# A step's products of the route, moved from ahead of both pairs of scores to between them

## The chip, the cores and the metric

The kernel runs on one core of a Trainium2 chip. The metric is device time in microseconds (us) from the start to the end of one execution. Engines: TensorE (PE in the rows; its weight loads are PEld), VectorE (DVE), ScalarE (ACT), GpSimd (POOL) and SyncE (SP), which issues most DMAs.

## The reference

One transformer layer for 4096 tokens of width 256: attention with 16 heads of 16 columns, a causal mask in the direction of later keys, and a linear bias by distance (ALiBi), then a mixture of 64 experts with a shared one. Cut to what matters:

```python
x = x + attention(layernorm(x), W_qkv, W_out)      # 16 heads, softmax over keys k >= q
y = layernorm(x)
scores = sigmoid(y @ gate_weight.T)                # 64 experts in 8 groups
# the best 4 groups by the sum of their two best, then the best 8 experts: topk_idx, topk_w
# each expert takes at most 256 tokens, in the order of tokens
h = silu(xe @ w1.T) * (xe @ w3.T);  ye = h @ w2.T  # per expert
shared = (silu(y @ shared_gate.T) * (y @ shared_up.T)) @ shared_down.T
x = x + sum over chosen experts of weight * ye + shared
```

## The kernel before

The program has four stages, one after the other: `project` (queries, keys, values), `attend_and_route`, `experts` and `add_up`. The change lies in the second, which begins near 150 us and whose main loop ends near 1939 us of the profiled span.

**Blocks, units, steps.** The 4096 queries are 8 blocks of 512. A block has four units, one for each group of four heads, 32 units in all. A unit of block b has 4 x (8 - b) steps, one for 128 keys: 32 steps in block 0, 28 in block 1, 4 in block 7. In each step TensorE makes two pairs of scores, keys by queries, one pair for two heads (`score_pair`, L918). ScalarE takes the exponential of each pair, 128x1024 (`exps`, L1099). Then TensorE multiplies the values with the four heads' exponentials into the bank `mix` (`mix_columns`, L934). From the fifth step of a unit on this is done in two halves of 256 columns: the first half (`start_mix`) stands between the two pairs of scores of the next step, the second (`end_mix`) behind them. Both halves need both exponentials of their step.

**Tiles.** The softmax needs the maximum of each query's row before its exponentials. So, beside each step, TensorE makes scores of the next unit the other way round, queries by keys, mostly four tiles of 128x512 per step (`score_tile`, L895), into a ring of three banks; VectorE takes each tile's maximum (`max_tile`, L1260; with the diagonal L1251). A tile may be written when the tile three before has been taken. When a unit's last tile is done, VectorE splits the maxima in two parts (`split_top`).

**The route beside it.** While block b is attended, the output of block b - 1 goes through its projection, the second norm, the router and the shared expert. TensorE's part of that are 14 products per block: `heads` (2), `proj` (2), `turn` (2), `logits` (1), `gate` (4), `count` (1), `out` (2). They are written into a bank of `pair`, in turn with the scores: there are two such banks, and each user waits until ScalarE has taken the user before last (`claim`, L885; `pair_users`, L278, numbers the users). ScalarE takes each product (`take`, L1122): one copy of 128x512, for a gate a tanh and a copy (L1139, L1140). VectorE's part are 48 portions ("ticks") of small operations (`route`, L1321). POOL adds residuals, stores and scatters rows; it gets x for the next block only behind the first scatters (`load_x`, L1195).

**Who comes when.** The order is fixed when the program is built. A step has four quarters, and VectorE takes one tile in each (`tile_parts`, L260). `tick_places` (L205) spreads VectorE's 48 portions evenly over the quarters of a block, and puts a product into the step where the portion of its own number falls (`filling`). A portion that reads a product (`FILLED_FOR`, L202) must stand at least two quarters behind the start of the product's step:

```python
        if t in FILLED_FOR:
            at = max(at, 4 * filling[FILLED_FOR[t]] + 2)
```

In a step TensorE does: two tiles; the extras (`extras_at`, L268: the turned mix of the unit before, the next unit's maxima, and the products); the first pair of scores; the first half of the last step's mix; two tiles; the second pair of scores; the second half of the mix. ScalarE takes the extras, then the two exponentials.

Of the kernel before, what the change touches and what calls it, by code (L numbers as in the profile page):

```python
# [154 lines left out]
def n_steps(u):  # L155
    return TB * n_chunks(u)
# [45 lines left out]
FILLED_FOR = {5: 2, 6: 3, 20: 19, 24: 21, 28: 25, 32: 29, 36: 33, 44: 41}  # L202


def tick_places(b):  # L205

    steps = HG * n_steps(HG * (b + 1))
    quarters, filling = [], {}
    for t in range(TICKS):
        at = 4 * FIRST_STEP + t * (4 * (steps - FIRST_STEP) - 8) // TICKS  # L210
        last = quarters[-1] if quarters else at
        at = max(at, last)
        if t in FILLED_FOR:
            at = max(at, 4 * filling[FILLED_FOR[t]] + 2)
        if fills_at(b, t):
            filling[t] = max(-(-(last - 1) // 4), at // 4)
        quarters.append(at)
    assert quarters[-1] < 4 * steps
    return quarters, filling
# [14 lines left out]
def fills_in(u, i):  # L234

    qb = block_of(u)
    if qb < 1:
        return []
    at = u % HG * n_steps(u) + i
    return [f for t, step in PLACES[qb - 1][1].items() if step == at for f in fills_at(qb - 1, t)]  # L240
# [27 lines left out]
def extras_at(u, i):  # L268

    out = []  # L270
    if u and i == TURN_STEP:
        out.append(("turned", u - 1))
    if u + 1 < UNITS and i == n_steps(u) - AHEAD + 1:
        out.append(("top", u + 1))
    return out + fills_in(u, i)


def pair_users():  # L278

    users = [("top", 0)]  # L280
    for u in range(UNITS):
        for i in range(n_steps(u)):
            users += extras_at(u, i) + [("scores", u, i, 0), ("scores", u, i, 1)]
    users.append(("turned", UNITS - 1))
    for tick in range(TICKS_LAST):
        users += fills_at(NB - 1, tick)
    return users
# [315 lines left out]
def attend_and_route(nc, scope, sb, sem, x, w_out, e_bias, q_rows_d, k_rows_d, c_masks, c_diagonal, c_eye, c_before, c_tri,  # L603
# [7 lines left out]
    top = sb(scope, "top", [P, TB, HJ])  # L611
# [114 lines left out]
    users = pair_users()  # L726
# [57 lines left out]
    with nc.Block() as block:  # L784
# [90 lines left out]
        def _(pe):  # L875
# [22 lines left out]
            def score_tile(v, t):  # L898
                r, n, j, hidden = mixed_tile_of(t)
                if t == 0:  # L900
                    queries_loaded(v)
                if t % (TB * HJ) == 0:
                    chunk_loaded(v, r)
                if tile_place(v, t) >= RING:
                    pe.wait_ge(tiles_maxed, n_tiles(0) + tile_place(v, t) - RING + 1)
                tile_scores(v, tile_bank(v, t), r, n, j, hidden).then_inc(tile_filled, 1)
# [138 lines left out]
            for t in range(0, n_tiles(0), 2):  # L1045
                r, n, j, hidden = tile_of(t)
# [17 lines left out]
            for u in range(UNITS):  # L1064
                for i in range(n_steps(u)):
                    parts = parts_at[u, i]
                    for tile in parts[0] + parts[1]:
                        score_tile(*tile)
                    for extra in extras[u, i]:
                        if extra[0] == "turned":  # L1070
                            turn_mix(extra[1])
                        elif extra[0] == "top":
                            top_rows(extra[1])
                        else:
                            fill(*extra)
                    score_pair(u, i, 0)
                    step_before = (u, i - 1) if i else (u - 1, n_steps(u - 1) - 1)
                    if step_before[0] >= 0 and mix_in_two(step_before[1]):
                        start_mix(*step_before)
                    for tile in parts[2] + parts[3]:  # L1080
                        score_tile(*tile)
                    score_pair(u, i, 1)
                    if step_before[0] >= 0:
                        end_mix(*step_before)
# [7 lines left out]
        def _(act):  # L1092
            def exps(u, i, l):
                n = step_width(i)
                filled_by_pe(act, ("scores", u, i, l))
                if l == 0 and steps_before[u] + i + 1 > PROBS:

                    act.wait_ge(pv_done, steps_before[u] + i + 1 - PROBS)
                nc.scalar.activation(probs[:, i % PROBS, 2 * l:2 * l + 2, 0:n],  # L1099
                                     pair_of(("scores", u, i, l))[:, :, 0:n], ACT.Exp).then_inc(pair_taken, 1)  # L1100
# [46 lines left out]
            for u in range(UNITS):  # L1147
                for i in range(n_steps(u)):
                    for extra in extras[u, i]:
                        if extra[0] == "top":  # L1150
                            copy_top(extra[1])
                        elif extra[0] == "turned":
                            take_turned(extra[1])
                        else:
                            take(*extra)
                    if u and i == 1:
                        take_mix(u - 1)
                    exps(u, i, 0)
                    exps(u, i, 1)
            take_mix(UNITS - 1)  # L1160
            take_turned(UNITS - 1)
# [565 lines left out]
```

## Time and profile before

| | us |
|---|---|
| median of 3 runs | 2355.82 (2351.68 to 2359.37) |
| the profiled execution's own time | 2354.43 |
| its span, first to last instruction | 2352.7 |
| TensorE busy | 2077.4 (88%) |
| VectorE busy | 1694.3 (72%) |
| ScalarE busy | 1314.6 (56%) |
| GpSimd busy | 601.5 (26%) |
| mean granted clock of TensorE | 0.934 |

The busy time is an average over four stages with different limits. The loop of the change runs from 208 to 1939 us; there are no products of the route in block 0, which ends at 552 us. Ends of matmuls are modelled, so starts are compared.

### The profile page before, as it was taken

How to read it: one execution, taken by the hardware profiler on the slowest of the kernel's cores; microseconds unless marked ns; L12 is line 12 of the kernel's file. 1: busy time of each engine (PE TensorE's matmuls, PEld its weight loads, DVE VectorE, ACT ScalarE, POOL GpSimd, SP SyncE). 2: the span in 40 equal slices, each digit the busy share in tenths (PEclk: the TensorE clock that was granted, in tenths of full speed). 3: DMA queues.
4: the chain of work that ended last, by engine and by line, in shares of the span. 5: the costliest groups of instructions: out<-in, count | busy, mean ns of one | idle time of the engine just before them, and what ended most of it. 6: DMA issues, size and time to landing. Idle time of an engine off the chain costs nothing. (4 is left out here: it accounts for less than half of the span.)

```text
span 2352.7 us, 43479 instructions
## 1 busy us (share of the span) xinstructions
PE 2077.4 (88%) x16414; PEld 1033.9 (44%) x16414; DVE 1694.3 (72%) x3908; ACT 1314.6 (56%) x1640; POOL 601.5 (26%) x587
## 2 busy tenths in 40 slices
PE   6958999999999999999999999999999984387880
PEld 4513344344444444444444444444445553366670
DVE  3578999988999878988888888878877754122221
ACT  2201777777777776766766666666665641122330
POOL 2400111112000023000330033005023346566782
PEclk9955999999999999999999999999999987699995
DMA  6853344445222234222322232223231106299987
GB/s 211 319 119 93 117 144 137 133 148 164 69 59 68 71 99 123 67 59 70 103 71 60 66 93 72 55 76 92 59 94 46 49 17 233 76 221 218 183 149 238
DMA packets 212910, 266.89 MB, mean 113 GB/s; under 512 B 38146, under 2 KB 135084, under 8 KB 212688
## 3 DMA queue, kind: packets, MB, share of 16 engines
q1 hardware_dynamic: 171584, 200.36, 29.6%
q0 software_dynamic: 39440, 59.06, 10.8%
q10 hardware_dynamic: 1680, 4.72, 0.5%
q8 instruction: 130, 2.13, 0.4%
q14 instruction: 76, 0.62, 0.1%
HBM read 177.19 MB, written 119.72 MB: 126 GB/s over the span
## 5 line engine op out<-in xcount | busy, mean ns | idle before, releaser
L1099 ACT ACTIVATE probs<-pair 128x1024 f32<-128x1024 f32 (+3 forms) x1152 | 1095.0, 955 | 314.1 <-PE pair L918 230.0
L1260 DVE TENSOR_REDUCE maxima<-ring 128x1 f32<-128x512 f32 x1680 | 1062.1, 684 | 147.9 <-PE ring L895 144.5
L934 PE MATMUL mix<-probs,vals 128*32 128x256 f32 (+3 forms) x8192 | 676.9, 402 | 0.6 <-ACT probs L1099 0.4
L895 PE MATMUL ring<-keys,queries 50*128 50x512 f32 (+3 forms) x2176 | 648.6, 483 | 28.9 <-DVE maxima L1260 14.6
L918 PE MATMUL pair<-queries,keys 58*128 58x512 f32 (+3 forms) x2304 | 560.5, 410 | 7.6 <-ACT gate_up L1140 4.0
L895 PEld LDWEIGHTS ring<-keys,queries 50*128 50x128 f32 x2176 | 265.4, 186 | 516.6 <-DVE maxima L1260 313.2
L1251 DVE CUSTOM_DVE_ANT_0 ring<-ring,diagonal 128x512 f32<-128x512 f32 x496 | 234.6, 513 | 97.5 <-PE ring L895 96.2
L934 PEld LDWEIGHTS mix<-probs,vals 128*32 128x32 f32 x8192 | 163.2, 108 | 310.2 <-issue 208.9
L1210 POOL DMA_INDIRECT slots<-rows,index x256 | 251.2, 981 | 163.0 <-DVE index L1463 88.1
L918 PEld LDWEIGHTS pair<-queries,keys 58*128 58x128 f32 x2304 | 260.4, 189 | 58.8 <-issue 34.2
L1658 POOL DMA_INDIRECT acc<-ye,slot_n x128 | 197.3, 1542 | 87.3 <-ACT ye L1616 61.0
L1224 POOL TENSOR_TENSOR total_in<-total,chosen 128x64 f32<-128x64 f32 x8 | 3.0, 376 | 837.4 <-DVE chosen L1426 837.4
L1631 DVE COPY slot_t<-pair 128x512 f32<-128x512 f32 x64 | 44.3, 692 | 122.0 <-PE pair L1566 122.0
L1578 PE MATMUL pair<-slot_t,weights 128*128 128x256 f32 x512 | 128.4, 396 | 0.0
L1185 POOL DMA_DIRECT2D slots<-empty x64 | 34.8, 543 | 330.0 <-PE pair L918 246.0
L1566 PE MATMUL pair<-ident,slot_n 128*128 128x128 f32 x256 | 42.3, 289 | 85.7 <-DMA slot_n<-slots 85.4
L1616 ACT ACTIVATE ye<-ring,slot_n 128x256 f32<-128x256 f32 x128 | 53.7, 471 | 87.4 <-DMA acc<-ye,slot_n 77.6
L1578 PEld LDWEIGHTS pair<-slot_t,weights 128*128 128x128 f32 x512 | 97.0, 200 | 11.7
L1638 DVE TENSOR_TENSOR xhid<-pair,xsilu 128x256 f32<-128x256 f32 x64 | 27.2, 425 | 102.3 <-ACT xsilu L1608 102.3
L1107 ACT COPY top_out<-pair 8x512 f32<-8x512 f32 x32 | 18.4, 576 | 126.1 <-PE pair L970 126.1
L895 PE MATMUL pair<-keys,queries 50*128 50x512 f32 (+3 forms) x128 | 49.0, 767 | 39.1 <-DVE maxima L1492 18.7
L1608 ACT ACTIVATE xsilu<-pair 128x256 f32<-128x256 f32 x64 | 24.6, 384 | 100.0 <-PE pair L1578 99.9
(154 smaller groups left out, 1581.8 us busy)
## 6 DMA issues: line engine op xcount, KB each, us to landing
keys<-qk_parts SPq DMA_DIRECT2D x864, 64.0 KB
vals<-v_padded SPq DMA_DIRECT2D x144, 256.0 KB, 2.9
weights<-in_experts SPq DMA_DIRECT2D x64, 384.0 KB, 6.7
slots<-empty POOLq DMA_DIRECT2D x64, 324.0 KB, 2.8
slot_n<-slots SPq DMA_DIRECT2D x64, 324.0 KB, 3.6
qk_parts<-parts SPq DMA_DIRECT2D x32, 512.0 KB, 2.9
queries<-qk_parts SPq DMA_DIRECT2D x192, 64.0 KB
v_padded<-vpad SPq DMA_DIRECT2D x8, 1024.0 KB, 5.0
```

The costliest lines, as they stand in the source:

```text
L895: return nc.tensor.matmul(into[:, 0:QB - hidden], queries[rows, u % QUERIES_KEPT, l, n * P:(n + 1) * P], keys[rows, (chunks_before[u] + r) ...
L918: last = nc.tensor.matmul(into[:, a, 0:n], keys[rows, at, l, k % TB * P:(k % TB + 1) * P], queries[rows, u % QUERIES_KEPT, l, 0:n], start= ...
L934: last = nc.tensor.matmul(mix[VW * j:VW * (j + 1), first:end], vals[:, at, k % TB, VW * j:VW * (j + 1)], probs[:, i % PROBS, j, first:end] ...
L1099: nc.scalar.activation(probs[:, i % PROBS, 2 * l:2 * l + 2, 0:n], pair_of(("scores", u, i, l))[:, :, 0:n], ACT.Exp).then_inc(pair_taken, 1)
L1210: nc.gpsimd.indirect_dma_start(slots_d, bass.IndirectOffsetOnAxis(ap=index8[:, n, k:k + 1], axis=0), rows[:, b % 2, n, :], None, bounds_ch ...
L1251: return nc.vector.tensor_tensor_reduce(scores, scores, diagonal[:, 0:width], 1.0, LOWEST, ALU.add, ALU.max, maxima[:, n, j:j + 1, 0])
L1260: nc.vector.tensor_reduce(maxima[:, n, j:j + 1, r], tile_bank(v, t)[:, 0:QB - hidden], AX.X, ALU.max).then_inc(tiles_maxed, 1)
L1566: last = nc.tensor.transpose(pair[e % 2][:, 0, c * CAP + s * P:c * CAP + (s + 1) * P], slot_n[:, e % LOADS, s, c * P:(c + 1) * P], ident[:])
L1578: last = nc.tensor.matmul(pair[e % 2][:, 1, k * CAP:(k + 1) * CAP], weights[:, e % W_KEPT, first:first + FE], slot_t[:, e % 2, c, :], star ...
L1616: nc.scalar.activation(ye[:, e % 4, s, :], ring[:, e % 2, s * D:(s + 1) * D], ACT.Copy, scale=slot_n[:, e % LOADS, s, W_COL + e:W_COL + e ...
L1631: nc.vector.tensor_copy(slot_t[:, e % 2].rearrange("p c s -> p (c s)"), pair[e % 2][:, 0, :]).then_inc(slot_copied, 1)
L1658: nc.gpsimd.indirect_dma_start(acc_d[a], bass.IndirectOffsetOnAxis(ap=slot_n[:, e % LOADS, s, ID_COL:ID_COL + 1].bitcast(I32), axis=0), ye ...
```

## The change

The products no longer stand among the extras ahead of the first pair of scores. TensorE makes them between the two pairs, behind the first half of the mix and the second two tiles; ScalarE takes them between the two exponentials; `pair_users` numbers them so. VectorE's portions that read a product must now stand four quarters behind the start of the product's step instead of two.

```diff
@@ tick_places
         if t in FILLED_FOR:
-            at = max(at, 4 * filling[FILLED_FOR[t]] + 2)
+            at = max(at, 4 * filling[FILLED_FOR[t]] + 4)
@@ extras_at
-    return out + fills_in(u, i)
+    return out
@@ pair_users
-            users += extras_at(u, i) + [("scores", u, i, 0), ("scores", u, i, 1)]
+            users += extras_at(u, i) + [("scores", u, i, 0)] + fills_in(u, i) + [("scores", u, i, 1)]
@@ TensorE's loop
                     for extra in extras[u, i]:
                         if extra[0] == "turned":
                             turn_mix(extra[1])
-                        elif extra[0] == "top":
+                        else:
                             top_rows(extra[1])
-                        else:
-                            fill(*extra)
                     score_pair(u, i, 0)
...
                     for tile in parts[2] + parts[3]:
                         score_tile(*tile)
+                    for b, kind, n in fills_in(u, i):
+                        fill(b, kind, n)
                     score_pair(u, i, 1)
@@ ScalarE's loop
                     for extra in extras[u, i]:
                         if extra[0] == "top":
                             copy_top(extra[1])
-                        elif extra[0] == "turned":
+                        else:
                             take_turned(extra[1])
-                        else:
-                            take(*extra)
                     if u and i == 1:
                         take_mix(u - 1)
                     exps(u, i, 0)
+                    for b, kind, n in fills_in(u, i):
+                        take(b, kind, n)
                     exps(u, i, 1)
```

What it moves, first on TensorE, around the last gate of block 1 (unit 6, step 20; L985 with `sg_t` and `su_t` is the product). Before:

```order
L918 MATMUL pair<-queries,keys 128x512 x2
L934 MATMUL mix<-probs,vals 32x256 x4
L895 MATMUL ring<-keys,queries 128x512 x2
L985 MATMUL pair<-turned_t,sg_t 128x256 x2
L985 MATMUL pair<-turned_t,su_t 128x256 x2
L918 MATMUL pair<-queries,keys 128x512 x2
L934 MATMUL mix<-probs,vals 32x256 x4
L895 MATMUL ring<-keys,queries 128x512 x2
```

And with the change:

```order
L895 MATMUL ring<-keys,queries 128x512 x2
L918 MATMUL pair<-queries,keys 128x512 x2
L934 MATMUL mix<-probs,vals 32x256 x4
L895 MATMUL ring<-keys,queries 128x512 x2
L985 MATMUL pair<-turned_t,sg_t 128x256 x2
L985 MATMUL pair<-turned_t,su_t 128x256 x2
L918 MATMUL pair<-queries,keys 128x512 x2
L934 MATMUL mix<-probs,vals 32x256 x4
```

The rows around the product read alike, but the pair of tiles ahead of it is now the second of the step, and the scores behind it are the second pair. On ScalarE at the same place, before:

```order
L1140 COPY gate_up<-pair 128x512
L1099 ACTIVATE probs<-pair 128x1024 x16
L1139 ACTIVATE gate_tanh<-pair 128x256
L1140 COPY gate_up<-pair 128x512
L1099 ACTIVATE probs<-pair 128x1024 x10
```

And with the change:

```order
L1140 COPY gate_up<-pair 128x512
L1099 ACTIVATE probs<-pair 128x1024 x16
L1139 ACTIVATE gate_tanh<-pair 128x256
L1140 COPY gate_up<-pair 128x512
L1099 ACTIVATE probs<-pair 128x1024 x9
```

The tanh and the copy come one exponential later: nine instead of ten of them follow up to the end of the unit. On VectorE the two programs differ in two places only. This is all of it: portion 20 of the route of block 5, done in block 6 (L1368), moves behind a tile's maximum (L1251), and a normalization in block 7 (L1283) comes ahead of two gates:

```order
 L1251 ISA ring,maxima<-ring,diagonal 128x256
 L1251 ISA maxima 128x1
+L1251 ISA ring,maxima<-ring,diagonal 128x512
+L1251 ISA maxima 128x1
 L1368 TENSOR_SCALAR e_logit<-e_logit 128x256
-L1251 ISA ring,maxima<-ring,diagonal 128x512
-L1251 ISA maxima 128x1
 L1251 ISA ring,maxima<-ring,diagonal 128x128
 L1251 ISA maxima 128x1
...
 L1317 TENSOR_TENSOR lo<-lo_a,lo_b 128x64
 L1279 RECIPROCAL inv_sum<-heads 128x16
+L1283 TENSOR_TENSOR attended<-heads,inv_sum 128x4x64
 L1471 SCALAR_TENSOR_TENSOR silu<-gate_tanh,gate_up 128x256
 L1474 SCALAR_TENSOR_TENSOR hid<-silu,gate_up 128x256
```

Elsewhere VectorE's portions stand between the same maxima as before. The streams of GpSimd and SyncE are the same in both programs, and each product is in the same step as before.

## Rows read from the trace of the kernel before

**Rows 1.** The page's busy times; the stretch of block 1 (us, busy and count by engine, clock).
```profile
PE 2077.4 (88%) x16414; PEld 1033.9 (44%) x16414; DVE 1694.3 (72%) x3908; ACT 1314.6 (56%) x1640; POOL 601.5 (26%) x587
...
552.00:876.00 324.00, 317.11 (x2828) 135.70 (x2826) 283.40 (x604) 231.74 (x254) 18.15 (x22) 1.00 0.28 79
```
**Rows 2.** Timeline of a gate's step (start, us, engine; idle before and releaser in brackets).
```profile
773.11 0.49 PE L895 MATMUL ring<-keys,queries 50*128 50x512 f32 x2
...
775.46 0.51 PE L918 MATMUL pair<-queries,keys 58*128 58x512 f32 x2
...
775.85 0.58 ACT L1140 COPY gate_up<-pair 128x512 f32<-128x512 f32 x1
775.90 0.64 PE L934 MATMUL mix<-probs,vals 128*32 128x256 f32 x8
...
776.32 1.96 ACT L1099 ACTIVATE probs<-pair 128x1024 f32<-128x1024 f32 x2
...
777.00 1.29 DVE L1260 TENSOR_REDUCE maxima<-ring 128x1 f32<-128x512 f32 x2 [2.07 <-PE ring L895]
777.13 0.64 PE L934 MATMUL mix<-probs,vals 128*32 128x256 f32 x8
...
778.21 0.41 DVE L1398 TENSOR_TENSOR tied<-same,tri 128x256 f32<-128x256 f32 x1
...
778.66 0.43 DVE L1401 TENSOR_TENSOR ahead<-tied,over 128x256 f32<-128x256 f32 x1
...
778.99 0.50 PE L895 MATMUL ring<-keys,queries 50*128 50x512 f32 x1
...
779.74 0.50 PE L895 MATMUL ring<-keys,queries 50*128 50x512 f32 x1 [0.25 <-DVE maxima L1260]
```
**Rows 3.** Timeline of the plain half steps behind it.
```profile
780.20 3.83 DVE L1260 TENSOR_REDUCE maxima<-ring 128x1 f32<-128x512 f32 x6
780.40 0.64 PE L934 MATMUL mix<-probs,vals 128*32 128x256 f32 x8
780.51 1.03 ACT L1099 ACTIVATE probs<-pair 128x1024 f32<-128x1024 f32 x1 [0.97 <-PE pair L918]
...
781.64 0.64 PE L934 MATMUL mix<-probs,vals 128*32 128x256 f32 x8
...
782.21 0.54 PE L895 MATMUL ring<-keys,queries 50*128 50x512 f32 x2
...
782.55 0.43 PE L918 MATMUL pair<-queries,keys 58*128 58x512 f32 x2
...
782.91 0.64 PE L934 MATMUL mix<-probs,vals 128*32 128x256 f32 x8
```
**Rows 4.** Timeline behind a product that ScalarE takes in one copy.
```profile
832.64 0.50 PE L918 MATMUL pair<-queries,keys 58*128 58x512 f32 x2
832.75 0.59 ACT L1144 COPY x_tile<-pair 128x512 f32<-128x512 f32 x1 [1.89 <-PE pair L985]
...
833.23 1.03 ACT L1099 ACTIVATE probs<-pair 128x1024 f32<-128x1024 f32 x1
```
**Rows 5.** TensorE's waits from 552 to 1939 us (us in total, times, longest).
```profile
PE pair L918 <- ACT gate_up L1140: 4.0, 11, 0.6
...
PE pair L918 <- ACT x_tile L1144: 1.1, 4, 0.3
```
**Rows 6.** Timeline of the product of the counts in block 5.
```profile
1727.05 0.67 PE L997 MATMUL pair<-chosen,earlier 128*128 128x256 f32 x2 [1.03 <-issue]
```
**Rows 7.** Block 7: a wait, the stretch at the lower clock, the load's end.
```profile
1894.71 0.63 PE L991 MATMUL pair<-ident,rows 128*128 128x128 f32 x4 [2.49 <-DVE rows L1363]
...
1895.60:1909.20 13.60, 12.83 (x74) 8.85 (x71) 4.17 (x11) 4.51 (x8) 7.81 (x8) 0.50 0.05 9
...
1954.70 1.29 DVE L1327 TENSOR_TENSOR x<-x,x_tile 128x512 f32<-128x512 f32 x2 [12.11 <-DMA x_tile<-in_L_attn_x]
```

## The prediction

> **What bounds the kernel now.** I read the page first, then the stretches by block of queries, then the timeline around single products, then the waits, and last the way out of the loop that the change touches. On the page TensorE is busy for 88% of the span, its weight loads for 44%, VectorE for 72% [rows 1]. In the stretch of block 1 TensorE is busy 317 of 324 us, VectorE 283, ScalarE 232 [rows 1]: inside the loop of attention TensorE is at its end, and VectorE close behind.
>
> The timeline says how the loop is paced. In a plain step the first half of a mix starts at 780.40, the second at 781.64, the next step's first at 782.91: 1.24 and 1.27 us for a half step, 2.51 for a step [rows 3]. Three things need nearly the same time. VectorE takes six maxima in 3.83 us, so four in about 2.5. TensorE hardly pauses. And there is a loop through ScalarE: the last exponential of a step starts at 780.51, takes 1.03, and the mix that reads it starts at 781.64, 0.10 us after its end [rows 3]. **Whoever delays the second exponential of a step delays TensorE.**
>
> Now a product, that of a gate. The pair of tile scores ahead of it starts at 773.11, the scores behind it at 775.46: 2.35 us, where a plain step has 0.34 (782.21 to 782.55) [rows 2, 3]; from those scores to the mix it is 0.44 instead of 0.36. So a product costs 2.01 + 0.08 = 2.1 us of TensorE, all of it exposed. VectorE stands idle for 2.07 us in that time, since the ring holds three tiles [rows 2]. What VectorE has queued when the gap begins is hidden in it; what comes later is not: portion 33 (two operations, 0.41 and 0.43 us) stands after the fourth tile of that same step, and TensorE's two tile scores of the step behind, which otherwise start together, start at 778.99 and 779.74, 0.75 us apart [rows 2].
>
> **The product itself.** 98 products move, in the steps of blocks 1 to 7; none is added or taken away. The gap lies behind the fourth tile instead of the second, as long as before: 2.1 us each, before and after. Change 0. SP's and POOL's streams stay as they are, with every DMA, so no queue is passed by a moved issue.
>
> **VectorE's portions.** The rule of "two quarters later" binds only where portions stand densely: by the order, VectorE's stream differs in two places alone, portion 20 of block 6, and the normalization of the last block's unit. So VectorE does the same things in the same sequence, and the gap moves past them. Since the ring holds three tiles, the gap covered what stood from the third quarter of the step before to the second of its own; it will cover the four quarters of its own step. By the planner's tables portion 33 is in the last quarter of a gate's step in all of blocks 1 to 6. In the first three its 0.75 us go [rows 2]; in the last three, where a step has fewer tiles or other portions crowd in, I count 0.4 each: 3 x 0.75 + 3 x 0.4 = 3.45 us. Of the other portions, the splits of a unit's maxima and the normalizations, some 7 us of VectorE's work come under cover in ten steps and 6 us lose it in nine, counted from the tables and sized by the 0.2 to 0.9 us that such an operation or two take beside the 0.84 of portion 33. What that nets lies between a loss of 1 us and a gain of 2; I take a gain of 0.75. Together **-4.2 us**, from -2.4 to -6.5 (all six at 0.75, and the 2).
>
> **The second exponential.** ScalarE takes a product out of its bank in the order of the stream. Before, the copy stood ahead of both exponentials of the step, and the mix that needs them came two half steps and a bit behind the product; now it stands between them, and the mix comes after one half step and a bit. From the rows: with the scores behind the product as zero (775.46), a gate's tanh and copy end at 0.97, the next exponential starts at 0.86 and would end at 1.03 more, 1.89; with the 0.10 of [rows 3] the mix can start at 1.99. TensorE itself would be there at 1.67 (777.13) [rows 2]. The mix waits 0.3 us, and nothing gives it back, as TensorE has no slack. Of the 24 gates in blocks 1 to 6, seven stand in the first four steps of a unit, where the mix isn't halved and comes later; 17 x 0.3 = **+5.1 us**. For a take of one copy (0.59 us) the exponential starts 0.59 after the scores [rows 4], ends at 1.62 and frees the mix at 1.72, against 1.67: 0.04 or nothing. 48 such takes: **+1.9 us**, from 0 to 3.4 (at 0.07).
>
> **Waits that go.** The scores of a step's second pair wait for the product's copy where no tile or mix stands between: 4.0 us in 11 places over the loop [rows 5]. Four of those belong to block 7 and are counted there; the other 1.9 us go, as the bank that the second pair now needs is that of the first exponential, long done. The same holds for some 0.5 us at other copies. The product of the counts waits 1.03 us for VectorE's choice in block 5 [rows 6]; scores, mix and two tiles (1.24 us) now stand before it, so about 0.9 go. Together **-3.3 us**, from -1.5 to -4.
>
> **Block 7 (from 1865 us).** Its 16 steps hold 14 products. TensorE waits 2.49 us for VectorE's rows ahead of a transposition [rows 7], and now has one pair of scores and two tiles to do in that time. The gates' four waits go, but a wait for the exponential behind the copy comes in two of them. What leaves the block is not the last score: POOL adds the copies of the last two products, stores them, scatters and only then loads the next x, and VectorE waits 12.11 us for that load [rows 7]. So only what brings those two products earlier counts. I take **-1.2 us**, from +0.5 to -2.5.
>
> **Sum.** -4.2 + 5.1 + 1.9 - 3.3 - 1.2 = **-1.7 us**. The profiled run took 2354.4 us (span 2352.7), so it would be 2352.7; it lay 1.4 us under the median of the three runs, 2355.8, so on that scale **2354.1 us**. A measurement of this kernel can tell about 0.3% from no change, some 7 us: the forecast is no change.
>
> A rule weighed against this: the Trainium skill, "Perfetto Trace Analysis", section "Identifying the Most-Contended Engine", says that TensorE's busy share tells little of its headroom and that the weight loads' share is the better sign; VectorE's occupancy is to be believed as it stands. By it TensorE at 44% would have room, VectorE would be the engine that counts, and all that comes under cover would be pure gain. The trace speaks against it here: 2.1 us of products cost 2.1 us while VectorE idles for 2.07 [rows 2].
>
> **Rivals.**
> 1. *ScalarE's take decides (slower).* The place is the mix behind each product, its price 0.3 us, and the point from which it decides is a take that lets the exponential start later than 0.54 us after the scores, since 1.03 + 0.10 must fit before 1.67. If every gate (28) pays 0.3 and each of the 70 others 0.07, that is 13.3 us; if less of the cover is collected (-2.4) and of the waits (-1.5), the sum is +9: 2365 us on the median's scale. For it: the lag of 0.10 in plain steps shows no reserve. Against: seven or more gates have a later mix, and near a unit's end VectorE, not TensorE, is late.
> 2. *VectorE is what counts (faster).* All 12.4 us of work that I count in covered quarters (portion 33 six times at 0.87 with its gap, and the 7 us) are gained, the uncovered 6 cost nothing as ring and step have slack there, and ScalarE's delay falls into VectorE's time: 2355.8 - 12.4 = 2343 us. Against: the idle 2.07 us in every product. This is what the skill's rule above would make of it.
> 3. *The clock of block 7 (faster).* From 1895.6 to 1909.2 the granted clock was 0.50, the level of 1.2 GHz, right behind the wait of 2.49 us; 12.83 us of TensorE work lie in it [rows 7]. If the shorter wait leaves it at 2.4 GHz, up to half of that goes, of which I estimate 4 to 5 us, and with my sum it is 2349 us. The Trainium skill, "TensorE: Matmul & The Clock Gate", section "What's actually happening", has the clock fall when the engine was idle and return with work, which allows both outcomes.
> 4. *The change does next to nothing:* VectorE's order hardly moves, and TensorE's products cost the same at either place: 2355.8.
>
> **Chances.** My case, gains and delays cancelling within a few us: 0.59. Rival 1: 0.14; rivals 2 and 3 together 0.19; rival 4: 0.08. Faster by over 0.3% is rivals 2 and 3 with a corner of my own range: 0.20; slower is most of rival 1: 0.13; the same 0.67. The terms' bounds give some -8 to +5 if all fell on one side (-6.5 + 5.1 - 4 - 2.5 and -2.4 + 5.1 + 3.4 - 1.5 + 0.5); with rival 3's clock and part of rival 1 the range is 2345 to 2362.
>
> **What would show it.** Right: around gates in the middle of a unit the mix two starts behind the product is late by 0.3 us with ScalarE's exponential as releaser, and VectorE's idle time in a product's gap falls where a portion of the same step stands late; the pair 0.75 us apart behind portion 33 starts together; the waits of scores for gate_up and of the counts for the choice are gone. Wrong: a product whose step grows by clearly less or more than 2.1 us, a mix that isn't late behind a gate, or a stretch of blocks 1 to 6 that changes by over 7 us.

## The result, and the profile after

| | kernel before | changed kernel |
|---|---|---|
| median | 2354.42 us (10 runs, 2351.58 to 2363.46) | 2370.39 us (10 runs, 2360.24 to 2381.08) |
| the profiled execution | 2354.43 us | 2369.36 us |
| mean granted clock in it | 0.934 | 0.930 |

The changed kernel is slower: ratio 1.0064, with a 95% interval from 1.0044 to 1.0084. That is 16 us by the medians, beyond the 0.3% that a measurement tells from no change and outside the range given. Ratios, here and in the experiments, leave out runs that lie over 1.5% above the fastest of the same kernel; medians hold all runs.

On the page after, TensorE's line answers to the one in [rows 1]: the same instructions, 9.9 us more of busy time.

```profile
PE 2087.3 (88%) x16414; PEld 1039.1 (44%) x16414; DVE 1692.5 (71%) x3908; ACT 1314.8 (56%) x1640; POOL 600.8 (25%) x587
```

First what the prediction had expected to see. This is the timeline of the same gate's step as in [rows 2], now in the changed kernel (start, us, engine; idle before and releaser in brackets):

```profile
768.79 0.42 DVE L1398 TENSOR_TENSOR tied<-same,tri 128x256 f32<-128x256 f32 x1
769.24 0.42 DVE L1401 TENSOR_TENSOR ahead<-tied,over 128x256 f32<-128x256 f32 x1
769.45 0.50 PE L918 MATMUL pair<-queries,keys 58*128 58x512 f32 x2
...
769.84 0.58 ACT L1140 COPY gate_up<-pair 128x512 f32<-128x512 f32 x1
...
770.30 1.96 ACT L1099 ACTIVATE probs<-pair 128x1024 f32<-128x1024 f32 x2
770.45 0.49 PE L895 MATMUL ring<-keys,queries 50*128 50x512 f32 x2
...
771.49 0.64 PE L934 MATMUL mix<-probs,vals 128*32 128x256 f32 x8 [0.30 <-ACT probs L1099]
```

Both mechanisms are there. Portion 33 (768.79 and 769.24) now lies beside the product, and the two tiles behind it start together at 770.45 instead of 0.75 us apart. The exponential comes behind the take, at 770.30, 0.85 us after the scores, and the mix waits 0.30 us for it. TensorE's waits from 543 to 1948 us (us in total, times, longest) say the same for the loop; the waits of the scores for `gate_up` and `x_tile` [rows 5] are no longer in that list, and the 2.49 us for VectorE's rows [rows 7] have become 0.3:

```profile
PE mix L934 <- ACT probs L1099: 4.8, 20, 0.3
...
PE pair L991 <- DVE rows L1363: 0.3, 1, 0.3
```

So far this would cancel. Where the time went shows in the stretches of blocks 2 to 6 (us, busy and count by engine, **TensorE's granted clock**, DMA share, GB/s). After:

```profile
869.10:1149.80 280.70, 275.17 (x2444) 119.53 (x2446) 243.57 (x541) 199.11 (x223) 38.71 (x42) 1.00 0.30 83
1149.80:1394.80 245.00, 239.78 (x2060) 105.91 (x2062) 203.31 (x477) 166.68 (x191) 39.18 (x42) 0.98 0.27 72
1394.80:1602.60 207.80, 202.08 (x1676) 91.32 (x1677) 163.55 (x412) 133.24 (x159) 38.37 (x42) 0.95 0.27 71
1602.60:1760.20 157.60, 152.78 (x1292) 72.88 (x1292) 123.45 (x348) 100.84 (x127) 38.34 (x41) 0.97 0.28 75
1760.20:1875.70 115.50, 109.81 (x908) 57.96 (x910) 83.52 (x285) 68.73 (x95) 39.29 (x42) 0.94 0.21 53
```

And before:

```profile
876.70:1160.00 283.30, 277.85 (x2446) 120.37 (x2442) 243.36 (x540) 199.13 (x223) 38.84 (x42) 0.99 0.30 83
1160.00:1400.00 240.00, 235.02 (x2062) 104.59 (x2058) 203.33 (x476) 166.39 (x191) 39.15 (x43) 1.00 0.27 74
1400.00:1601.00 201.00, 196.25 (x1680) 89.42 (x1676) 163.65 (x412) 133.59 (x159) 38.63 (x42) 0.97 0.28 73
1601.00:1754.50 153.50, 148.81 (x1296) 71.65 (x1292) 123.43 (x348) 100.63 (x127) 38.29 (x41) 1.00 0.28 77
1754.50:1865.90 111.40, 106.53 (x911) 56.48 (x908) 83.96 (x284) 68.77 (x95) 39.07 (x42) 0.97 0.21 55
```

Blocks 3 to 6 take 5.0, 6.8, 4.1 and 4.1 us more, each at a lower granted clock; where the clock is lower before, in block 2, the kernel before is the longer one. VectorE's busy time is the same to 0.5 us. From block 1 to the last step of unit 29 it is 1339.1 against 1358.9 us. (Block 0, whose code is the same, took 8.5 us less in the changed kernel's execution, as its clock came up to 2.4 GHz at 220 instead of 243 us; profiled executions differ by such things, so the runs below count.)

**Where the clock falls.** A fall means here that the granted clock drops from 1.00 to 0.50 for some microseconds. Mostly this is at the start of a unit (units are numbered from 0): between block 1 and the last step of unit 29 of the changed kernel's profile it falls in the fifth step of units 12, 17, 21, 24 and 25, in the first of unit 29, and further on in units 16 and 19. The first four steps of a unit have narrow scores (512, 384, 256, 128 columns), so there TensorE waits for VectorE's maxima. This is unit 12 of the changed kernel; the product is `heads` (L991):

```profile
1159.53 0.50 PE L895 MATMUL ring<-keys,queries 50*128 50x512 f32 x1 [0.33 <-DVE maxima L1260]
...
1161.01 0.45 PE L918 MATMUL pair<-queries,keys 58*128 58x512 f32 x2
1161.32 1.18 PE L895 MATMUL ring<-keys,queries 50*128 50x512 f32 x2
1162.43 1.11 PE L991 MATMUL pair<-ident,attended 128*128 128x128 f32 x4
1163.47 0.79 PE L918 MATMUL pair<-queries,keys 58*128 58x512 f32 x2
```

and the stretches around it, after:

```profile
1159.00:1162.30 3.30, 2.84 (x22) 1.28 (x21) 3.30 (x6) 1.51 (x3) 2.60 (x3) 0.99 0.25 54
1162.30:1172.50 10.20, 10.20 (x55) 4.08 (x54) 5.19 (x9) 5.25 (x7) 0.00 (x0) 0.50 0.18 53
```

and at the same place before, where the product stands ahead of the scores:

```profile
1169.40:1172.70 3.30, 2.97 (x26) 1.62 (x25) 3.30 (x6) 1.16 (x4) 2.54 (x3) 1.00 0.26 55
1172.70:1182.90 10.20, 10.18 (x86) 4.80 (x84) 7.76 (x13) 7.49 (x10) 0.25 (x1) 1.00 0.17 51
```

In the 3.3 us ahead, TensorE did 22 instructions instead of 26, and was busy 2.84 us instead of 2.97. Then its clock fell to 0.50, the level of 1.2 GHz, and in 10.2 us it did 55 instead of 86. The product took 1.11 us instead of 0.66. The Trainium skill, "TensorE: Matmul & The Clock Gate", section "A second HAM failure mode: psum-queue depth-cycling", tells of a kernel in which short idle moments between groups of matmuls let the clock go up and down; the rows agree as to the direction.

What a fall costs can be read where one program fell in one execution and not in another. In a second profile of the changed kernel (after_again below) unit 12 doesn't fall: from the start of its fifth step to that of its ninth it takes 13.79 us there, and 17.79 here. In unit 8 it is the other way round, 17.77 us there and 13.76 here. So a fall of 10.2 us costs 4.0 us.

**A part that isn't the clock.** In unit 8 neither profile has a fall, and yet the step with `heads` takes 3.07 us after, and 2.61 before. Before, from the step's first tiles on:

```profile
887.65 0.56 PE L895 MATMUL ring<-keys,queries 50*128 50x512 f32 x2
...
888.14 0.66 PE L991 MATMUL pair<-ident,attended 128*128 128x128 f32 x4
...
888.72 0.50 PE L918 MATMUL pair<-queries,keys 58*128 58x512 f32 x2
...
889.06 0.41 PE L895 MATMUL ring<-keys,queries 50*128 50x512 f32 x2
...
890.26 0.50 PE L895 MATMUL ring<-keys,queries 50*128 50x512 f32 x2
```

After:

```profile
879.98 0.55 PE L895 MATMUL ring<-keys,queries 50*128 50x512 f32 x2
...
880.31 0.46 PE L918 MATMUL pair<-queries,keys 58*128 58x512 f32 x2
880.63 0.18 PEld L895 LDWEIGHTS ring<-keys,queries 50*128 50x128 f32 x1 [0.30 <-DVE maxima L1260]
...
881.25 0.18 PEld L895 LDWEIGHTS ring<-keys,queries 50*128 50x128 f32 x1 [0.44 <-DVE maxima L1260]
...
881.68 0.66 PE L991 MATMUL pair<-ident,attended 128*128 128x128 f32 x4
...
883.05 0.49 PE L895 MATMUL ring<-keys,queries 50*128 50x512 f32 x2
```

A `heads` product is 0.58 us long (888.14 to 888.72), not 2.1. VectorE is behind here, and before, the product stood in the time in which TensorE had to wait for it anyhow: the tiles at 889.06 start at once. Now the tiles wait, 0.30 and 0.44 us before their weights load, and the product comes on top.

### The profile page after: what moved, and what is told of

The parts are those of the page before. It is cut to its first block and busy times, and to the rows that moved or that the text cites. A ratio compares the mean times of both kernels' runs of the same rounds, so it can differ in the third digit from the quotient of the medians.

```text
span 2367.6 us, 43479 instructions
## 1 busy us (share of the span) xinstructions
PE 2087.3 (88%) x16414; PEld 1039.1 (44%) x16414; DVE 1692.5 (71%) x3908; ACT 1314.8 (56%) x1640; POOL 600.8 (25%) x587
## 5 line engine op out<-in xcount | busy, mean ns | idle before, releaser
L1251 DVE CUSTOM_DVE_ANT_0 ring<-ring,diagonal 128x512 f32<-128x512 f32 x496 | 234.8, 513 | 108.3 <-PE ring L895 107.1
```

What stands on the lines that cost most here:

```text
L1251: return nc.vector.tensor_tensor_reduce(scores, scores, diagonal[:, 0:width], 1.0, LOWEST, ALU.add, ALU.max, maxima[:, n, j:j + 1, 0])
```

## The experiments

Theories: **clock and heads** (the loss comes from the `heads` products, partly as lost cover and partly as falls of the clock), **ScalarE's take** (rival 1 of the prediction), **VectorE's portions**. Each kernel was timed beside the kernel before on the same chip; every ratio is to that. The scatter on these chips was larger than in the first measurement (35 runs of the kernel before: 2341.93 to 2372.19 us), so intervals are some 0.2 to 0.3% to each side. The table's last two columns are from the one profile of each kernel: us at a clock of 0.50 from the start of block 1 to the last step of unit 29, and falls that begin in a step with `heads` in blocks 1 to 6, of six possible units.

| kernel | median us | ratio (95%) | mean clock of the runs | us at 0.50 | falls at `heads` |
|---|---|---|---|---|---|
| before (profile of the first measurement) | | 1 | 0.933, 0.933, 0.936, 0.934 on four chips | 23.9 | 0 |
| four_quarters | 2354.43 | 0.9993 (0.9968 to 1.0018) | 0.934 | 17.1 | 0 |
| heads_ahead | 2356.61 | 0.9991 (0.9963 to 1.002) | 0.934 | 23.9 | 0 |
| wide_before | 2352.12 | 0.9977 (0.9954 to 0.9999) | 0.937 | 20.5 | 0 |
| wide_more | 2352.01 | 0.9984 (0.9954 to 1.0014) | 0.938 | 10.2 | 0 |
| heads_earlier | 2361.91 | 1.0022 (0.9993 to 1.0051) | 0.934 | 17.1 | 0 |
| changed kernel | 2370.39 | 1.0064 (1.0044 to 1.0084) | 0.930 | 58.0 | 2 |
| after_again | 2372.9 | 1.0086 (1.006 to 1.0113) | 0.927 | 85.3 | 4 |
| wide_after | 2368.62 | 1.0048 (1.0028 to 1.0068) | 0.932 | 30.7 | 1 |
| heads_between | 2368.64 | 1.0028 (0.9995 to 1.0061) | 0.929 | 102.4 | 2 |
| gates_ahead | 2370.63 | 1.0038 (1.0004 to 1.0072) | 0.928 | 99.0 | 1 |
| after_fed | 2368.84 | 1.0068 (1.0045 to 1.0091) | 0.930 | 58.0 | 0 |
| before_fed | 2362.6 | 1.003 (1.0012 to 1.0048) | 0.932 | 61.4 | 0 |
| wide_fed | 2349.64 | 0.9985 (0.9968 to 1.0002) | 0.940 | 3.4 | 0 |
| held_before | 2348.36 | 0.9962 (0.9939 to 0.9984) | 0.941 | 6.8 | 0 |
| held_after | 2358.94 | 1.002 (0.9992 to 1.0049) | 0.938 | 13.7 | 0 |
| held_rest | 2353.04 | 0.9962 (0.9937 to 0.9988) | 0.941 | 6.8 | 0 |

**VectorE's part alone** (four_quarters):

```diff
-            at = max(at, 4 * filling[FILLED_FOR[t]] + 2)
+            at = max(at, 4 * filling[FILLED_FOR[t]] + 4)
```

> The kernel before with VectorE's rule alone changed (four quarters instead of two behind the start of a product's step); TensorE and ScalarE in the old order. The theories: the clock (what the change costs is TensorE's granted clock, which falls to 0.50 more often near the starts of units in blocks 3 to 6: 71.7 us of the loop behind block 0 in the profile of the changed kernel, 37.5 before), ScalarE's take (the second exponential waits behind a product's copy: 0.3 us per gate, up to 0.07 at the others), and VectorE's portions (its later order itself costs). Clock and take: within 3 us of the kernel before, low-clock time of 30 to 50 us. Portions: slower by 8 to 15 us.

Measured 0.9993: VectorE's later portions cost nothing by themselves that this measurement could show.

**Heads alone.** heads_ahead splits the products between the two places (a list `BETWEEN` of kinds, asked in `extras_at`, `pair_users` and both loops):

```diff
+BETWEEN = ('proj', 'turn', 'logits', 'gate', 'count', 'out')
-    return out
+    return out + [f for f in fills_in(u, i) if f[1] not in BETWEEN]
...
-            users += extras_at(u, i) + [("scores", u, i, 0)] + fills_in(u, i) + [("scores", u, i, 1)]
+            users += extras_at(u, i) + [("scores", u, i, 0)] + between_in(u, i) + [("scores", u, i, 1)]
```

> The changed kernel with the 14 products heads put back ahead of both pairs of scores; the other 84 stay between. Clock: three of the falls in the changed kernel's profile begin in the step of a heads product (units 12, 24, 29), and with what comes back in their steps cost 4.8, 2.4 and 1.8 us; they should go, and the time fall by 4 to 9 us against the changed kernel, so to 2361 to 2366 us. Take: 14 copies at 0 to 0.07 us, so at most 1 us faster than the changed kernel.

The converse has only `heads` in that list, and leaves block 7 in the old order:

> The converse of heads_ahead: the old order, in which only the 12 heads products of blocks 1 to 6 are moved between the pairs of scores (those of block 7 and all others stay ahead; VectorE's rule has four quarters). Theory, heads: the loss sits in these products alone. Ahead of the scores of a unit's fifth step they fill time in which TensorE waits for VectorE anyhow (step 4 of unit 8 takes 2.61 us with the product before and 3.07 after the change, the step behind 3.28 and 3.56), some 0.75 us per block, 4 to 5 us in six; and TensorE comes out of the narrow steps less busy, so that its clock falls more often: 5 to 9 us. So slower than the kernel before by 8 to 14 us, ratio 1.004 to 1.006. Take: 12 copies at 0 to 0.07 us, no difference (ratio 0.999 to 1.001). Sum of many small terms over all products: 12 of 98 products, so 1 to 2 us.

heads_ahead is back at the kernel before, 0.9991, further than the 4 to 9 us expected. heads_between has 1.0028 with an interval that includes 1 (by the medians it is 11.9 us slower, 2368.64 against 2356.7): by time it fits the theory in direction, and in size only by the medians. Its runs' clock is 0.929, against 0.933. The profiles point the same way: with 12 products moved the stretch from block 1 takes 1373.9 us at a clock of 0.96, with the other 84 moved 1341.3 at 0.99. They don't give the size, as the profiled execution of heads_between, 2387.97 us, lies 19 us above its median, and 44.4 of its 102.4 us at 0.50 are one fall in unit 17, which holds no `heads`. heads_between, then heads_ahead:

```profile
552.60:1926.50 1373.90, 1339.83 (x11422) 603.72 (x11420) 1119.93 (x2740) 916.95 (x1069) 231.29 (x248) 0.96 0.27 73
```

```profile
554.70:1896.00 1341.30, 1307.05 (x11422) 592.45 (x11420) 1119.34 (x2741) 914.53 (x1069) 230.65 (x248) 0.99 0.28 75
```

**The gates' takes** (gates_ahead: all but `gate` in the list):

> The changed kernel with its 28 gates put back ahead of both pairs of scores. Take: the mix no longer waits behind the gates' takes (20 waits, longest 0.3 us, in the changed kernel's profile), 4.8 us come back, and 2 to 3 us go where portion 33 stands uncovered again; if the take is what decides, the kernel is nearer to the one before by 5 us or more, ratio under 1.0045. Heads: it stays as slow as the changed kernel, ratio 1.005 to 1.008.

1.0038, from 1.0004 to 1.0072: it stays slower than the kernel before, but the interval holds both expectations. Its low clock stays too (0.928 over its runs). Settled only by held_rest below.

**Heads one step earlier**, still between the pairs (heads_earlier):

```diff
-    return [f for t, step in PLACES[qb - 1][1].items() if step == at for f in fills_at(qb - 1, t)]
+    early = 1 if qb < NB - 1 else 0
+    return [f for t, step in PLACES[qb - 1][1].items() for f in fills_at(qb - 1, t)
+            if step - (early if f[1] == "heads" else 0) == at]
```

> The changed kernel, all products between the pairs of scores, with the 12 heads products of blocks 1 to 6 one step earlier (the first in the fourth step of the block's first unit, where scores are 128 columns wide and TensorE waits for VectorE). Heads: in that step there is idle time again to cover them and they keep TensorE busy there; the direct 4 to 5 us come back and the clock falls less: ratio 0.998 to 1.002. If it is not the place in the narrow steps but the place between the pairs that costs, the kernel stays at 1.005 to 1.007.

Half right. The one profile has no fall at `heads`, and the runs' clock is that of the kernel before, 0.934; but 1.0022 lies just above what was expected, and the lost cover came back in small part only: in unit 8 the fourth to the ninth step take 18.73 us, where the changed kernel has 18.70 and the kernel before 17.96. So it is the step in which the product stands that goes with the falls, not the place between the pairs as such.

**More work for TensorE in the narrow steps** (wide_after, and wide_before as control):

```diff
+                wide = QB if i == 3 and 3 <= block_of(u) <= 6 else n
-                    last = nc.tensor.matmul(into[:, a, 0:n], keys[rows, at, l, k % TB * P:(k % TB + 1) * P],
-                                            queries[rows, u % QUERIES_KEPT, l, 0:n], start=True, stop=True)
+                    last = nc.tensor.matmul(into[:, a, 0:wide], keys[rows, at, l, k % TB * P:(k % TB + 1) * P],
+                                            queries[rows, u % QUERIES_KEPT, l, 0:wide], start=True, stop=True)
```

> The changed kernel, in which the scores of the fourth step of each unit of blocks 3 to 6 are made with all 512 columns instead of 128; nothing reads the further columns. That is more work for TensorE, 1536 columns in each of 16 units, in the step in which it is least busy (2.1 of 2.4 us). Clock: with TensorE busier in these steps the falls behind them become fewer; low-clock time in blocks 3 to 6, 54.6 us in the changed kernel's profile, falls under 25 us, and the kernel becomes faster than the changed one by 5 to 12 us in spite of its added work. Take: the falls are not the cause; the kernel becomes slower than the changed one by 0 to 5 us (16 units at up to 0.3 us that TensorE hasn't spare).

> The same widening of the fourth step in the kernel before: the control. It holds the same products in the old order. Clock: little to win, since blocks 3 to 6 of its profile have 17.1 us at the low clock (units 17 and 25), which cost some 4 us; the time is within 4 us of the kernel before, and the distance to the widened changed kernel shrinks from 16 us to 0 to 6. Take: slower than before by 0 to 5 us, and the distance to the widened changed kernel stays at 12 to 18 us.

A miss for the size: the time at 0.50 fell (30.7 us instead of 58.0; in blocks 3 to 6 20.5, under the 25 expected), but unit 24 fell again, and 1.0048 isn't told from 1.0064. The control came out faster than the kernel before, 0.9977, with added work, by an interval that just leaves out 1. So the widening was extended to all units (wide_more):

> The kernel before, with the scores of the fourth step of every unit (blocks 0 to 7) made 512 columns wide instead of 128. The widening of 16 units gave 0.9977 (0.9954 to 0.9999). Clock: TensorE's clock falls behind narrow steps in blocks 0 to 2 as well, so a further 0 to 4 us come, minus up to 0.1 us in each of 16 more units: ratio 0.995 to 0.999. Chance: the first ratio was noise, and the added work (some 0.2 to 0.6 us of matrix work in each of 32 units) shows: ratio 1.000 to 1.005.

0.9984: the sign holds, the interval includes 1.

**The work put where TensorE waits.** after_again is the changed kernel unaltered, as reference on this chip; after_fed makes the first scores of the fifth step twice in the first unit of a block (`u % HG` is 0 there):

```diff
+                if i == 4 and l == 0 and u % HG == 0 and 1 <= block_of(u) <= 6:
+                    for a in range(2):
+                        rows = slice(a * HALF, a * HALF + ROWS)
+                        nc.tensor.matmul(into[:, a, 0:n], keys[rows, at, l, k % TB * P:(k % TB + 1) * P],
+                                         queries[rows, u % QUERIES_KEPT, l, 0:n], start=True, stop=True)
```

> The changed kernel itself, beside the three that follow on the same chip, whose runs scatter more than those of the first measurement; its profile is a second look at where its clock falls. Clock with heads as the cause: falls in the fifth step of units 12 or 24, or in the first of 29, which hold heads products (in 4 of 4 profiles with these products between the scores in the fifth step, unit 24 falls; in 6 of 6 others it doesn't), and a mean granted clock over the runs that is 0.003 to 0.005 below that of the kernel before. If those falls were chance, other places, and the same mean clock as before. Ratio 1.004 to 1.008 in either case.

> The changed kernel, in which TensorE makes the first pair of scores of the fifth step twice in the first unit of blocks 1 to 6; the second copy overwrites the first. This is added work, 0.43 us in each of six units, in the time in which TensorE waits there for VectorE (0.30 and 0.44 us ahead of the tiles in unit 8), just before the heads product. Clock: with the wait filled the falls of units 12 and 24 go, and the kernel is faster than the changed one by 2 to 8 us though it does more. If the falls have another cause than TensorE's waits ahead of these products, they stay and the kernel is 0 to 2 us slower than the changed one.

> The same doubled scores in the kernel before, where the heads product stands ahead of them and TensorE doesn't wait behind them: the control. Both: the added work is exposed, 0.2 to 0.43 us in each of six units, so 1 to 3 us slower than the kernel before (ratio 1.000 to 1.002, not to be told from no change), and no change of the falls in units 12 and 24, since there are none.

after_again falls at `heads` in units 8, 16, 20 and 24, and its runs' clock is 0.009 under the kernel before: more than the 0.003 to 0.005 expected. In after_fed all falls at `heads` are gone, as expected of the clock; yet the kernel gains only 4 us, which the intervals don't tell from none, as units 18, 21, 22 and 25 fell. So the falls at `heads` are not all of the clock's loss. before_fed is slower than expected (1.003, not up to 1.002), with falls in five units that hold no `heads`: here added work did not help. What the doubled scores cost directly depends on their place: from the fourth to the ninth step unit 8 takes 18.72 us with them and 18.70 without in the changed order, where they stand ahead of the wait, and 18.15 against 17.96 in the old one.

**Both kinds of added work, everywhere** (wide_fed: the scores of the fourth step widened in all units, the first scores of the fifth doubled where `u % HG` isn't 0, in the order of the kernel before):

> A candidate to beat both: the kernel before with the fourth step's scores 512 wide in all units and the first scores of the fifth step made twice in the units that hold no heads product. Its falls so far are in the fifth step of units 10, 17 and 25, in front of which TensorE waits for VectorE (0.32 and 0.92 us in unit 25). Clock: these become rarer, the mean granted clock of the runs is at least as high as with the widening alone (0.937 against 0.933 before), ratio 0.995 to 0.999. If TensorE's activity there doesn't matter, the added work (up to 0.43 us in 21 units) shows: ratio 1.000 to 1.005.

0.9985, and only 3.4 us at 0.50. With the clock held so, the disputed parts could be measured nearly without its falls, in three more kernels: held_before is wide_fed again, held_after the changed kernel with the same work (doubled in all units of blocks 0 to 6, so also where `heads` stands, which cost 0.02 us in unit 8 above), held_rest the mix of both orders of heads_ahead.

> The kernel before with the fourth step's scores 512 wide in all units and the fifth step's first scores made twice in units without a heads product: as wide_fed, on another chip and as the reference of the next two. Clock: mean granted clock 0.005 or so above the kernel before, ratio 0.996 to 0.9995, and a smaller scatter. If the first result (0.9985, 0.9968 to 1.0002) was chance: 1.000 to 1.003.

> The changed kernel with the same added work, the doubled scores in the first units of blocks too. If the clock is the larger part of the loss (8 to 10 of 15 us) and the heads' lost cover the rest: clock as in held_before (0.937 to 0.941), and 4 to 7 us slower than held_before, ratio to the kernel before 1.000 to 1.002. If the loss is not the clock's, it stays 12 us or more slower than held_before, with the clock up. If added work here doesn't hold the clock (as in after_fed, where the units without heads fell), the clock stays at 0.930 and the ratio at 1.005 or above.

> held_before with the 84 products that are not heads moved between the pairs of scores, so heads_ahead with the added work. Heads: no difference to held_before beyond 3 us, as the prediction's other terms nearly cancel (-1.7 us). Take: 5 to 9 us slower than held_before.

held_before has 0.9962: **this version beats both kernels**, by 9 us here by the ratio, and by some 4 in wide_fed, whose interval just includes 1. held_after is 10.6 us slower than held_before by the medians, between the two expectations, and 13.7 by the ratios, which is within the second; its clock, 0.938, is 0.0025 lower. The stretch from block 1 to the last step of unit 29, held_before:

```profile
550.30:1887.20 1336.90, 1308.70 (x11460) 596.35 (x11456) 1119.53 (x2740) 915.83 (x1069) 231.37 (x248) 1.00 0.28 75
```

and held_after:

```profile
544.30:1892.20 1347.90, 1315.70 (x11472) 598.17 (x11468) 1119.61 (x2741) 915.92 (x1069) 230.53 (x248) 0.99 0.27 75
```

Of these 11.0 us, the steps at the remaining falls (units 16 and 25) hold 3.3; 7.7 are the change's direct cost, without the clock. Step by step, summed over a product's step and the two behind it: `heads` +5.0 in blocks 1 to 6 (0.35, 0.79, 0.79, 0.81, 0.79, 1.46), all else +2.7. held_rest is 2.9 us longer than held_before in that stretch (4.7 by the medians; the ratios are equal, 0.9962): gates 0 to 2 +3.2, the last gate, with portion 33, -1.0, the others together +0.7. So of the two expectations for it the 5 to 9 us of the take fail, and 3 us at most holds by the trace and the ratios, in the trace with the sign that the prediction had not.

Some of that rest is the same loss of cover. In unit 22 of held_rest gate 2 costs 0.75 us:

```profile
1693.56 0.42 DVE L1487 SCALAR_TENSOR_TENSOR silu<-gate_tanh,gate_up 128x256 f32<-128x256 f32 x1
...
1694.01 0.42 DVE L1490 SCALAR_TENSOR_TENSOR hid<-silu,gate_up 128x256 f32<-128x256 f32 x1
...
1695.69 0.18 PEld L901 LDWEIGHTS ring<-keys,queries 50*128 50x128 f32 x1 [0.42 <-DVE maxima L1276]
1696.11 1.13 PE L997 MATMUL pair<-turned_t,sg_t 128*128 128x256 f32 x4
```

A portion of 0.84 us stands in the first quarter of the product's own step. The fourth tile waits for VectorE, and only then comes the product that used to cover it.

**All runs together.** Within each kernel's runs, a mean granted clock lower by 0.01 goes with some 17 us. Brought to one clock with that, after_again is 6 us slower than the kernel before on its chip, and held_after 6 (by the medians) to 8 us (by the means) slower than held_before. An estimate: taking the 7.7 us of the trace as the direct cost leaves some 8 of the 16 us to the clock in the first measurement, and some 14 of 21.5 in after_again (the kernel before took 2351.4 us there).

## Why the prediction was wrong, point by point

- **"The product itself ... Change 0"** is the step that failed. The 2.1 us were read at a gate in the middle of a unit and taken for all 98 products. `heads` is 0.58 us of TensorE, and the first of a block's two stands in the fifth step of a unit, right behind the narrow steps, where VectorE is late: there it lay beside a wait and now lies behind it. Cost +5.0 us in place of 0, shown by held_after against held_before; and with `heads` alone put back, in heads_ahead, the loss is gone.
- **The clock** was only weighed for block 7, as a gain (rival 3). Elsewhere the sum held it as given. With `heads` behind the waits TensorE's clock falls in that very step: in 10 of the 30 unit starts of the five profiles in which `heads` stands between the pairs of the old step with no doubled scores, and in 0 of 72 of the other twelve. They make 13.6 of the 58.0 us at 0.50 in the changed kernel's profile and 34.1 of 85.3 in after_again's; at 4.0 us for a fall of 10.2, that is an estimated 5 and 13 us. By the estimate above the clock took about half of the loss in the first measurement and two thirds in after_again, with its sign opposite to rival 3. Of the part that fell in units without `heads` the runs don't show that the change caused it. In block 7 the stretch at 0.50 behind the shorter wait stayed as long, 13.65 us.
- **VectorE's portions, -4.2.** Where the sum saw a whole 0.75 us, blocks 1 to 3, it was so: with the gate's own 0.2 to 0.3 it nets -0.39 to -0.52. In blocks 4 to 6 the net is +0.5, -0.2 and +0.1. "It will cover the four quarters of its own step" was wrong: the product now comes behind the third and fourth tile, and if these have to wait for VectorE, the portions of the first quarters are paid before the gap begins.
- **The second exponential, +5.1 and +1.9.** Right in mechanism, too large in size: all waits of the mix for it are 4.8 us, 20 of them, where the two terms give 7.0. Some 14 stand behind gates and make about 3.2 us (0.2 to 0.3 each, where the sum had 17 of 0.3); the six others, four of them behind `heads`, make 1.5.
- **Waits that go, -3.3.** Those for `gate_up`, `x_tile` and the rows went, and the two steps around block 5's counts gained 0.5 each, of which the next step gave back 0.3; but in unit 19 the counts cost 0.6 more.
- **Block 7, -1.2.** With the clock held, its stretch up to the last step of unit 29 is 0.3 us longer in held_after than in held_before, and all that follows to the kernel's end 0.9 shorter (460.0 against 460.9): a gain of some 0.6.
- **Rival 1** had the sign, and 2365 us, but not the cause: the take is some 5 us, given back in part. **Rival 2** fails (and its 12.4 us should have been 12.2, six times 0.87 and 7): portions that came under cover gave what was expected in three blocks only, and what lost its cover cost TensorE time.
- The forecast's own sign of failure, a stretch of blocks 1 to 6 that changes by over 7 us, is what came: 1313.3 us before, 1331.5 after.

**What stays open.** Units without `heads` fall as well, in both orders and in changing places: four or five per profile in four of the five profiles just named (two in wide_after), one to five in the others. Whether the change makes those more frequent, and why a given unit falls in one execution and not in the next, the runs don't show. Nor do they show why the waits ahead of `heads` let the clock fall: that the falls come with that place is counted, the reason for it is argued.

## What to carry to other kernels

A product's price belongs to its place: read the wait beside each kind of place, not one product for all. Where the engine that feeds TensorE is late, work put ahead of the wait can be nearly free (the doubled scores of after_fed), and the same work behind it is paid: two `heads` of 0.58 us each cost 0.8 us more per block there. And before moving TensorE's work away from a stretch of narrow matmuls, look at the granted clock there: filling such a stretch, even with work that nobody reads, was worth more than the work cost in held_before, and was not in before_fed, so it has to be measured.

## What was not expected of the hardware

TensorE's clock fell in a loop in which it was busy for 98% of the time (239.78 of 245.00 us in block 3), behind a stretch with 2.84 of 3.30 us busy. Added matmuls made the kernel faster: held_before does 42 matmuls more than the kernel before, and widened ones, and takes 0.9962 of its time (before_fed, with 12 more, takes 1.003). The Trainium skill, "TensorE: Matmul & The Clock Gate", section "HAM oscillation — how this bites in real kernels", has padding as one of two remedies for a kernel of thin matmuls whose clock goes down and up. held_before agrees, in a kernel whose waits are tenths of a microsecond. And two executions of one kernel can differ by over 20 us, the slower at the lower mean clock (the kernel before on one chip: 2341.93 us at 0.940, 2372.19 at 0.925).
